# A two-layer cross-attention kernel: the last two chunks of the context stage in another order, and Wo prepared there

### What does this kernel compute?

```python
# layer 0 (D = 512, 16 heads of 32, context of 2,048 rows)
q = (x @ Wq + bq); k = (inp @ Wk + bk); v = (inp @ Wv + bv)
attn = softmax(einsum('bthd,bshd->bhts', q, k) / sqrt(32))
out = einsum('bhts,bshd->bthd', attn, v).reshape(b, t, D)
x = x + (out @ Wo + bo)
x = x + (gelu(x @ W1 + b1) @ W2 + b2)
# layer 1, second attention: its keys are projected in the same stage
k = (inp @ ca_kw + ca_kb)
```

### Which lines change?

In the stage that has early keys, the products of the last two chunks are sorted by product instead of by chunk: k0 of chunks 3 and 4, k2 of both, V of both. Wo is split into its parts during the last two products (ScalarE the high part, GpSimd the low part) in memory that the staged weights have left, and GpSimd adds bo to the rows there. The second piece of work on the mask moves to the fourth product from the end, and the waits of the score tiles in the last product are put more finely.

```diff
@@ project
+    if early:
+        both = [(c, m) for c, m in work if c >= CHUNKS - 2]
+        work = work[:-len(both)] + sorted(both, key=lambda pair: (pair[1], pair[0]))
-    first_of_chunk = [n == 0 or work[n - 1][0] != work[n][0] for n in range(N)]
-    last_of_chunk = [n + 1 == N or work[n + 1][0] != work[n][0] for n in range(N)]
+    first_of_chunk = [all(work[i][0] != work[n][0] for i in range(n)) for n in range(N)]
+    last_of_chunk = [n + 1 == N or first_of_chunk[n + 1] for n in range(N)]
...
+            early.weights_at = nc.sbuf_base
+            early.weights_parts = [nc.alloc_sbuf_tensor_at(f"{tag}_wo_{part}", [P, KT, D], F32R, offset=early.weights_at + 4 * KT * D * i)
+                                   for i, part in enumerate(("hi", "lo"))]
...
+        early_b_row = mask_tiles.m_in[:, 0, 0:D].bitcast(F32) if early else None
...
-            turns = [i for i in range(N) if work[i][0] > 0 and work[i][1] == 2][:MaskTiles.TILES]
+            turns = [i for i in range(N) if work[i][0] > 0 and work[i][1] == 2][:1] + [N - 4]
@@ project, SyncE
+                if early and n == N - 3:
+                    sp.wait_ge(mask_tiles.off_done, MaskTiles.TILES)
+                    sp.dma_start(early_b_row, row_bias(early.weights_bias)).then_inc(early_b_loaded, 16)
@@ project, TensorE
                 wait_from(pe, tile_done, i - 1)
+                if i == 1:
+                    pe.wait_ge(y_done, 4 * (N - 1))
...
-                        pe.wait_ge(y_done, 4 * n + max(g - 1, 0))
+                        pe.wait_ge(y_done, 4 * n + g - 1 if g > 0 else 4 * n - 3)
@@ project, ScalarE
+                if early and n == N - 2:
+                    act.wait_ge(early.weights_loaded, 16)
+                    act.wait_ge(w_done, KT * len(staged))
+                    for k in range(KT):
+                        nc.scalar.activation(early.weights_parts[0][:, k], early.weights_stage[:, k], ACT.Copy).then_inc(wo_hi_done, 1)
@@ project, GpSimd
+                pool.wait_ge(early.minus_done, EARLY)
+                for k in range(KT):
+                    pool.wait_ge(wo_hi_done, k + 1)
+                    nc.gpsimd.tensor_tensor(early.weights_parts[1][:, k], early.weights_stage[:, k],
+                                            early.weights_parts[0][:, k].bitcast(F32), ALU.subtract)
+                pool.wait_ge(early_b_loaded, 16)
+                for loaded in rows_loaded:
+                    pool.wait_ge(loaded, 16)
+                for tile, _ in row_loads:
+                    nc.gpsimd.tensor_tensor(tile, tile, early_b_row.unsqueeze(1).broadcast_to([P, tile.shape[1], D]), ALU.add)
@@ attention
+            wo_hi, wo_lo = keys.weights_parts
+            core.sbuf("wo_parts", [P, 2, KT, D])
...
-            if keys.weights is not None:
-                pool.wait_ge(b_loaded, 16)
-                nc.gpsimd.tensor_tensor(y, y, b_row.unsqueeze(1).broadcast_to([P, tiles, D]), ALU.add).then_inc(biased, 1)
...
-                if u * KB + k == PR - 1:
+                if u * KB + k == PR - 1 and keys.weights is None:
                     act.wait_ge(biased, 1)
```

More of the change, by code:

```diff
@@ L474, in project @@
         core = Core(nc, stack, tag)
+        if early:
+            early.weights_at = nc.sbuf_base
+            early.weights_parts = [nc.alloc_sbuf_tensor_at(f"{tag}_wo_{part}", [P, KT, D], F32R, offset=early.weights_at + 4 * KT * D * i)
+                                   for i, part in enumerate(("hi", "lo"))]
+            wo_hi_done = core.sem("wo_hi_done")
+            early_b_loaded = core.sem("early_b_loaded")
         w_stage = core.sbuf("w_stage", [P, 2, KT, D]) if staged else None
@@ L537, in mask_turn @@
         def mask_turn(n):
-            turns = [i for i in range(N) if work[i][0] > 0 and work[i][1] == 2][:MaskTiles.TILES]
-            return turns.index(n) if mask is not None and n in turns else None
+            if mask is None:
+                return None
+            turns = [i for i in range(N) if work[i][0] > 0 and work[i][1] == 2][:1] + [N - 4]
+            assert len(turns) == MaskTiles.TILES and turns[0] < N - 4
+            return turns.index(n) if n in turns else None
         def bank_of(n, g):
@@ L664, in _ @@
                 for g in range(GROUPS[n]):
-                    if last_of_chunk[n] and c + 1 < CHUNKS and not turned:
-                        turn(c + 1, g)
+                    if last_of_chunk[n] and n + 1 < N and not turned:
+                        turn(work[n + 1][0], g)
                     if tiles_ahead and n == N - 1:
-                        pe.wait_ge(y_done, 4 * n + max(g - 1, 0))
+                        pe.wait_ge(y_done, 4 * n + g - 1 if g > 0 else 4 * n - 3)
                     else:
@@ L731, in _ @@
                         split_weights(i)
+                if early and n == N - 2:
[3 more added lines that the diff above has]
+                        nc.scalar.activation(early.weights_parts[0][:, k], early.weights_stage[:, k], ACT.Copy).then_inc(wo_hi_done, 1)
                 W = columns(n)
                 for g in range(4):
-                    if last_of_chunk[n] and c + 1 < CHUNKS:
-                        keep_turned(c + 1, g)
+                    if last_of_chunk[n] and n + 1 < N:
+                        keep_turned(work[n + 1][0], g)
                     if is_t[n]:
@@ L964, in attention @@
             assert 4 * G * S >= feed.slots_bytes
+        if keys.weights is None:
+            wo_hi = core.sbuf("wo_hi", [P, KT, D], F32R)
+            wo_lo = core.sbuf("wo_lo", [P, KT, D], F32R)
+        else:
+            assert pair_above and keys.weights is wo and keys.weights_bias is bias and nc.sbuf_base == keys.weights_at
+            wo_hi, wo_lo = keys.weights_parts
+            core.sbuf("wo_parts", [P, 2, KT, D])
         o_hi = core.sbuf("o_hi", [P, KT, queries], F32R)
         o_lo = core.sbuf("o_lo", [P, KT, queries], F32R)
-        wo_hi = core.sbuf("wo_hi", [P, KT, D], F32R)
-        wo_lo = core.sbuf("wo_lo", [P, KT, D], F32R)
-        to_split = [(wo, wo_hi, wo_lo)] + ([ahead] if ahead else [])
+        to_split = [(wo, wo_hi, wo_lo)] + ([ahead] if ahead else []) if keys.weights is None else []
         if side:
@@ L977, in attention @@
                    for i in range(len(to_split))]
-        if keys.weights is not None:
-            assert pair_above
-            w_stage = [keys.weights_stage[:]]
         b_row = prob[:, PR - 1, 0:D]
@@ L1040, in attention @@
         y_ready = core.sem("y_ready")
-        w_loaded = [keys.weights_loaded] if keys.weights is not None else [core.sem(f"w_loaded{i}") for i in range(len(to_split))]
+        w_loaded = [core.sem(f"w_loaded{i}") for i in range(len(to_split))]
         if keys.weights is not None:
             core.sems.append(keys.weights_loaded)
-            assert keys.weights is wo and len(to_split) == 1
         w_hi_done = core.sem("w_hi_done")
@@ L1089, in _ @@
             load(0)
-            sp.dma_start(b_row, row_bias(bias)).then_inc(b_loaded, 16)
+            if keys.weights is None:
+                sp.dma_start(b_row, row_bias(bias)).then_inc(b_loaded, 16)
             for (weights, _, _), stage, there in zip(to_split, w_stage, w_loaded):
-                if keys.weights is None:
-                    sp.dma_start(stage, weights.rearrange("(k p) n -> p k n", p=P)).then_inc(there, 16)
+                sp.dma_start(stage, weights.rearrange("(k p) n -> p k n", p=P)).then_inc(there, 16)
             if side:
@@ L2054, in build_program @@
         keys0 = KeySlots(nc, "attn0_early", k0, 2, nc.sbuf_top - 4 * 6 * 2 * FIRST, FIRST, downwards=True)
-        keys0.weights = p["Wo"]
+        keys0.weights, keys0.weights_bias = p["Wo"], p["bo"]
         keys0.maxima = nc.alloc_sbuf_tensor_at("attn0_early_maxima", [P, 12], F32, offset=keys0.tile_at)
```

### Where does the old version spend its time?

The page is one execution under the profiler, slowest core; times in us unless marked ns, Lnnn a source line. Parts: engine busy times, 40 slices in busy tenths (PEclk is TensorE's granted clock), DMA queues, the critical chain, the costliest instruction groups (busy, mean ns, idle before and its releaser), DMA issues. The chain is left out here.

```text
span 832.0 us, 11580 instructions; the slowest of 8 cores (820.0 to 832.0 us)
## 1 busy us (share of the span) xinstructions
PE 739.3 (89%) x4419; PEld 512.8 (62%) x4419; DVE 441.0 (53%) x652; ACT 382.2 (46%) x714; POOL 417.6 (50%) x236
## 2 busy tenths in 40 slices
PE   4999999689999999987999798779797999995994
PEld 3888887554444444335999686546675666553883
DVE  2345442477877888615343223444577676316553
ACT  4422322025666666664643331345333666663651
POOL 4311001156889778892445284554433667782440
PEclk9999999879999999998999999699896999998898
DMA  6998778940333321302651355750899082002520
GB/s 179 275 283 168 192 181 113 252 120 5 87 91 91 91 72 23 98 2 68 198 166 37 126 191 89 168 149 1 190 215 197 11 189 102 1 2 89 165 89 30
DMA packets 56172, 99.77 MB, mean 120 GB/s; under 512 B 6054, under 2 KB 31526, under 8 KB 53030
## 3 DMA queue, kind: packets, MB, share of 16 engines
q1 hardware_dynamic: 56108, 98.95, 47.2%
HBM read 76.45 MB, written 22.28 MB: 119 GB/s over the span
## 5 line engine op out<-in xcount | busy, mean ns | idle before, releaser
L1189 POOL TENSOR_TENSOR attn_pair<-attn_prob 128x768 f32<-128x768 f32 (+1 forms) x98 | 198.4, 2032 | 85.6 <-ACT attn_prob L1414 66.1
L1414 ACT ACTIVATE attn_prob<-attn_ps_t 128x384 f32<-128x384 f32 (+1 forms) x384 | 181.2, 524 | 110.9 <-PE attn_ps_t L1267 107.0
L1500 DVE TENSOR_REDUCE attn_mx<-sums 128x1 f32<-128x1024 f32 x132 | 157.9, 1216 | 57.2 <-PE sums L1218 56.5
L1267 PE MATMUL attn_ps_t<-attn_early_q_st,attn_early_k_st 99*128 99x384 f32 (+1 forms) x512 | 138.7, 363 | 10.4 <-ACT attn_prob L1414 7.2
L1267 PEld LDWEIGHTS attn_ps_t<-attn_early_q_st,attn_early_k_st 99*128 99x128 f32 x512 | 82.0, 195 | 105.6 <-ACT attn_prob L1414 86.6
L1218 PE MATMUL sums<-attn_early_k_st,attn_early_q_st 96*128 96x512 f32 x264 | 88.3, 429 | 0.7 <-DVE attn_mx L1500 0.7
L1982 POOL TENSOR_TENSOR ff_w_lo<-feed_attn,ff_w_hi 128x1024 fp32r<-128x1024 f32 x16 | 41.0, 2563 | 46.3 <-ACT ff_w_hi L1922 46.3
L1962 DVE TENSOR_TENSOR ff_h_lo<-ff_h,ff_h_hi 128x384 fp32r<-128x384 f32 (+1 forms) x32 | 31.9, 998 | 57.9 <-ACT ff_h L1936 57.9
L741 ACT ACTIVATE ctx_t_hi<-ctx_ps_y,columns 128x512 fp32r<-128x512 f32 (+1 forms) x36 | 24.3, 677 | 81.6 <-PE ctx_ps_y L686 68.7
L277 POOL MEMSET attn_early_k_st<- 3x4096 f32 (+1 forms) x4 | 17.5, 4364 | 86.1 <-DVE ctx_t_lo L780 80.3
L780 DVE SCALAR_TENSOR_TENSOR ctx_t_lo<-ctx_ps_y,columns,ctx_t_hi 128x512 fp32r<-128x512 f32 (+1 forms) x36 | 26.2, 735 | 63.9 <-ACT ctx_t_hi L741 63.9
(11 more groups left out here) (261 smaller groups left out, 1474.7 us busy)
## 6 DMA issues: line engine op xcount, KB each, us to landing
attn_early_k_st<-k_hi SPq DMA_DIRECT2D x64, 256.0 KB, 8.1
k_hi<-ctx_t_hi SPq DMA_DIRECT2D x32, 256.0 KB, 6.2
k_lo<-ctx_t_lo SPq DMA_DIRECT2D x32, 256.0 KB, 7.6
attn_early_k_st<-k_lo SPq DMA_DIRECT2D x32, 256.0 KB, 7.8
feed_attn<-in_L_xattn_W SPq DMA_DIRECT2D x16, 512.0 KB, 6.0
feed_attn<-in_L_xattn_w SPq DMA_DIRECT2D x16, 512.0 KB, 3.9
piece_stage<-in_ctx SPq DMA_DIRECT2D x8, 512.0 KB, 4.4
ctx_x<-in_ctx SPq DMA_DIRECT2D x3, 1024.0 KB, 10.1
```

Source lines behind the costliest of these rows:

```text
L1189: nc.gpsimd.tensor_tensor(pair[:, pair_slot(n), :], prob[:, slot_of(u, 2 * p), :], prob[:, slot_of(u, 2 * p + 1), :], ALU.add).then_inc(pa ...
L1267: mm = nc.tensor.matmul(to, k_slot(slot)[0:ROWS, g, k * P:(k + 1) * P], q_st[0:ROWS, slot, g * queries:(g + 1) * queries], start=True, sto ...
L1414: nc.scalar.activation(prob[:, slot_of(u, k), j * BANK:(j + 1) * BANK], ps_t[:, j, 0:BANK], ACT.Exp, scale=SCALE).then_inc(exp_done, 1)
L1500: nc.vector.reduce_max(mx[:, u % 2, n:n + 1], tile, AX.X).then_inc(s_done, 1)
```

### How long did it take before?

| | before |
|---|---|
| median of 3 runs | 834.87 us (834.37 to 858.9) |
| the profiled execution, its time | 833.69 us |
| its span on the slowest core | 832.0 us (cores: 820.0 to 832.0) |
| TensorE busy | 739.3 us (89%) |
| VectorE, ScalarE, GpSimd busy | 441.0, 382.2, 417.6 us |
| moved by DMA | 99.77 MB, 120 GB/s on average |
| mean granted TensorE clock | 0.944 on that core |

### What did the forecast say?

The prediction took TensorE as the bound (busy all 90 us from 25 to 115 us). Gains 4.2 + 2.4 + 1.9 + 0.6 = 9.1 us, against perhaps a microsecond lost to the queues, gave 826.5 us, range 821.5 to 833.

### What happened to the run time?

The edit saved 0.63% of the run time.

| | before | after |
|---|---|---|
| median | 835.13 us (9 runs) | 832.07 us (9 runs) |
| ratio of the compared runs | | 0.9937, 95% interval 0.9914 to 0.996 |
| the profiled execution, its time | 833.69 us | 830.09 us |
| its span on the slowest core | 832.0 us | 827.8 us |
| its span, mean of the eight cores | 825.5 us | 821.4 us |

By the ratio the change makes the kernel 0.63% faster: 5.3 us (3.3 to 7.2 us) of 835. The medians, 3.1 us apart, are over all nine runs, while every ratio and every mean of spans over several runs leaves out the slow ones (here those of 858.9 and 857.11 us). The slowest core is now core 5, and all helper lines have moved down by the added lines (L632 is L650, L686 is L704, L1419 is L1450).

The account below looks back on a forecast made before the run.

Parts of the forecast that it names:

- The time won for the reload, "about 30 us": Last two context chunks: first keys done two products earlier give their reload about 30 us more, removing a 4.2 us wait.
- The wait for the evictions, 2.4 us: Before the last product: a product of values there, whose eviction waits for no store, removes TensorE's 2.4 us wait.
- The slow matmuls after the wait, 1.9 us: First score matmul pairs after the idle time: 1.22 us where later ones take 0.62; some 1.9 us goes with the waits.
- The copy of the maxima, 0.6 us: Start of attention: splitting Wo earlier takes 1.91 us from ScalarE ahead of this copy, but gains only 0.6 us.
- The queues under four key products: Four key products in a row: 11.3 MB take 50 us at 224 GB/s; tiles and banks hide it, perhaps a microsecond lost.
- The other side of it: Queues at only 180 GB/s: 11.3 MB take 63 us, reload late, TensorE waits about 12 us, 838 us; over 2% slower 0.02.
- The 4.2 us: Last context product: TensorE's wait for the reloaded first keys and queries, claimed to go entirely, 4.2 us.
- all on the path: Whole kernel: the claim that all 9.1 us of summed gains lie on the path.

Follow-up runs that it names:

- the repeat: The changed kernel run once more with no edit, for a second trace of all its cores; ratio to the kernel before 0.9932 (0.9905 to 0.9959).

### Why was the prediction right in direction and too large in size?

The forecast was 826.5 us, 8.4 us less than before, from two waits taken away (4.2 and 2.4 us), slow matmuls after them (1.9 us) and an earlier copy of the maxima (0.6 us), 9.1 us in all. Measured were 5.3 us (3.3 to 7.2). The time lies in the range.

- *The main cause.* The kernel is faster because the first keys are complete two products earlier, so that their reload lands before the last product needs it. With the new order alone, and Wo split as before, the kernel took 829.87 us (ratio 0.9907, 0.9873 to 0.9941), as fast as the whole change, and none of the eight cores waited for the reload. With the second keys put first, the rest as changed, the reload had one product's time again, TensorE waited 5.4 us for it on the mean of the cores, and the kernel took 840.7 us, 0.45% more than before the change.
- *The time won for the reload, "about 30 us"*: too large, without effect on the sum. In the changed kernel a product took 11.2 us (48 matmuls, 0.234 us apart), so two products are some 22 us, and this was enough.
- *The wait for the evictions, 2.4 us*: right in mechanism. With a product of values ahead of the last one, the wait fell from 2.0 to 0.3 us on the mean of the cores and was 0.3 us on the slowest. On single cores it was still 1.8 us in all (2.1 us in the repeat), behind the evictions of the key products.
- *The slow matmuls after the wait, 1.9 us*: right. With no wait ahead of them the first score pairs took 0.63 and 0.62 us and followed each other within 1.2 us at a granted clock of 1.00, where they had taken 1.22 and 1.06 us and 2.3 and 2.0 us from one to the next, at a granted clock of 0.50.
- *The copy of the maxima, 0.6 us*: right. With Wo and its bias moved alone the wait for the copy fell from 1.5 to 0.9 us, and the kernel's ratio was 1.0014 (0.9986 to 1.0043): by itself it can't be measured.
- *The queues under four key products*: right. They moved 247 and 238 GB/s, ScalarE idled 7.9 us ahead of an eviction until a store had landed, and TensorE lost 0.3 us. The other side of it, that the reload would land late for want of bandwidth, did not come true with the changed order.
- *Mis-sized: the sum, as it was read from one core.* The 4.2 us were those of the slowest core of one execution. Over the eight cores of that trace the wait for the reload was 1.1 to 4.5 us, 2.7 on the mean, and the one for evictions 2.0. At the first exponential the cores are ahead by 7.6 us in the first pair of traces and by 5.8 and 6.4 us in the repeat and with the order alone, not by 9.1.
- *The step that failed: "all on the path".* The sum was carried to the end unchanged. From the first exponential to the second queries of layer 1 the changed kernel took 412.6 and 412.7 us in its two traces, the kernel before 409.4 in its one. That trace of before is a short execution (mean span 825.5 us, where 19 executions average 827.5), so on the average less than these 3 us is given back: over all executions the mean spans stand 5.4 us apart, which leaves about 1 to 2 us, by estimate. Part of it, at most about 1 us, may be the wait for the self-attention key weights, 1.9 and 1.3 us for 0.45: their load took 10.5 and 9.6 us on the mean of the cores for 8.9. With half of that load left out the wait was gone in both kernels and their mean spans stood 6.2 us apart for 5.4, but the uncertainty is as large as this difference, and in that stage the changed kernel stayed 0.8 us the longer one, for 1.4 and 0.7 us with the whole load. So this part is not shown.
- *Argued, not shown: that neighbouring cores' loads now meet.* The load is slower where two neighbouring cores (0 and 1, 2 and 3, and so on) issue it close together (correlation -0.75 over 24 pairs, if neighbours start together), and the old wait had put neighbours 4.3 us apart where they had been 1.7. But in the repeat the loads were issued 5.8 us apart, about as before (6.2), and its stretch is as long; and no run set the distance of the cores with all else the same.
- *What stays open*: the rest of what is given back, some 2 us in the traces, in the self-attention that follows the projections. In the traces with the new order (the changed kernel, with the whole and with half the load, and the order alone) TensorE idles 17.5 to 17.8 us there, in those with the old order 16.4 to 17.0 us, and its granted clock is 0.884 to 0.894 on the mean for 0.903 to 0.914. No run took it apart.

### What carries over to other kernels?

A wait for data that goes out to memory and comes back is cured by its place in the order of the work: put the product that feeds the round trip as far ahead as its own inputs allow, and check that the product just before the consumer drains without the queues. Read the size of a wait on every core, not on the slowest of one execution, and compare a stretch of one trace with the average of many executions before its length is explained. When eight cores run the same program, a wait that is removed may also have kept neighbours apart. That was not proven here, but it is worth a look at loads further on before the whole gain is booked at the end.

### What did the runs show of the hardware that was not expected?

- The time of a 1.0 MB load went with when the neighbouring core issued its own, counted from each core's own start: 11.2 us within 3 us of it (5 pairs), 8.8 us beyond 5 us (15 pairs). This is a correlation over traces, with no run made for it.
- After a wait of 4.2 us a pair of score matmuls took 1.22 us for 0.62; after 8.5 us it was 1.22 us and then twice 1.05 us, 6.5 us of work at a granted clock of 0.50 instead of 4.
- With four tiles and four banks, 7.9 us of idle time of ScalarE ahead of an eviction cost 0.3 us of idle time on TensorE.
